# Cross attention in a two-layer Perceiver kernel: scores on 32 rows per head group, values spread by transfers

### What is the reference?

```python
def _L0_xattn_ref(q, k, v, Wq, bq, Wk, bk, Wv, bv, Wo, bo):
    ...
    qh = (q @ Wq + bq).reshape(B, LQ, HEADS, D_K).transpose(0, 2, 1, 3)
    kh = (k @ Wk + bk).reshape(B, LKV, HEADS, D_K).transpose(0, 2, 1, 3)
    vh = (v @ Wv + bv).reshape(B, LKV, HEADS, D_K).transpose(0, 2, 1, 3)
    scale = 1.0 / np.sqrt(D_K)
    scores = jnp.einsum('bhqd,bhkd->bhqk', qh, kh) * scale
    attn = jax.nn.softmax(scores, axis=-1)
    out = jnp.einsum('bhqk,bhkd->bhqd', attn, vh)
    concat = out.transpose(0, 2, 1, 3).reshape(B, LQ, D_MODEL)
    return concat @ Wo + bo
...
    x = x + _L0_xattn_ref(_layernorm(x, axis=-1), ctx_512, ctx_512, L0_xattn_Wq, L0_xattn_bq, L0_xattn_Wk, L0_xattn_bk, L0_xattn_Wv, L0_xattn_bv, L0_xattn_Wo, L0_xattn_bo)
...
    x = x + _L1_xattn_ref(_layernorm(x, axis=-1), ctx_512, L1_xattn_Wq, L1_xattn_Wkv, L1_xattn_Wo)
```

### What was edited?

The scores of a head group are contracted over the 32 rows of that group alone (the heads of a group are now neighbours), two groups at a time, each group on its own 32 rows of the array and into its own bank. The masked query operand shrinks from 2048 to 512 columns per tile. The projections are plain fp32 without a split; two sequences lie on the two halves of the partitions. The values are made with the context as the weights operand, straight in the layout of the weighing (32 context rows by channels), copied out of PSUM once, and spread over `VB` by four transfers per pair of sequences; so `VB` is read with a stride of 64 elements. The 257th context row is folded into the weighing's accumulation, and the value bias is added to `x` once. VectorE's order is now maximum, transposition of the step before, maximum, transposition; the weighing is two steps behind the scores, and TensorE issues it between the two score pairs. The host side permutes weights and context to match.

```diff
-        self.whi, self.wlo = sb("whi", [P, 3, D], F32R), sb("wlo", [P, 3, D], F32R)
-        self.ctx_raw = sb("ctx_raw", [P, BT, KVP])
-        self.ctx_hl = [sb(f"ctx_hl{n}", [P, BT, KVP], F32R) for n in range(2)]
-        self.VB = [sb(f"vb{n}", [P, BT * 256 // 32, J, G, DH]) for n in range(2)]
-        self.zero = sb("zero", [P, 1])
+        sb = lambda n, sh: cx.enter_context(nc.sbuf_tensor(f"cross_{n}", sh, F32))
+        self.ctx = [sb(f"ctx{n}", [P, 2, KVP]) for n in range(2)]
+        self.VB = [sb(f"vb{n}", [P, 2, J, DH, KB * 2 * G]) for n in range(2)]
...
+def load_context(sp, s, B, W, t, p):
+
+    wait(sp, s["ctx_loaded"], 16 * t)
+    wait(sp, s["v_mm"], 2 * (t - 1))
+    sp.dma_start(B.ctx[p][:, :, :], W["ctx"][:, bass.ds(2 * t, 2), :]).then_inc(s["ctx_loaded"], 16)
...
-        qbd = [sb(f"qbd{n}", [P, BT, J * G, S]) for n in range(2)]
+        qbd = [sb(f"qbd{n}", [P, BT, J, S]) for n in range(2)]
...
+        pj = ps("pj", [P, 2, 512])
+        by_dim = pj[:, 0, :].rearrange("p (d k c) -> p d k c", d=DH, k=KB)
...
+            def spread_values(t, p, m):
+
+                wait(sp, s["v_spread"], 64 * (2 * t + m))
+                sp.wait_ge(s["v_copied"], 2 * t + m + 1)
+                wait(sp, s["pv_done"], 4 * (t - 2) + 2 * m + 2)
+                for j, r in enumerate(quarter):
+                    sp.dma_start(VB[p][r, m, j].rearrange("p d k -> p (d k)"),
+                                 VS[p][r, m, 0:512]).then_inc(s["v_spread"], 16)
+            load_context(sp, s, B, W, 1, 1)
+            for t in range(T):
+                spread_values(t, t % 2, 0)
+                spread_values(t, t % 2, 1)
+                if t + 2 < T:
+                    load_context(sp, s, B, W, t + 2, t % 2)
...
                 wait(pool, s["pair_scored"], 8 * (t - 1))
                 nc.gpsimd.tensor_tensor(
-                    qbd[p][:, b, :, :],
-                    QT[:, ds(P * t + S * b, S)].unsqueeze(1).broadcast_to([P, J * G, S]),
-                    con["qmask"].unsqueeze(2).broadcast_to([P, J * G, S]), ALU.mult).then_inc(s["qbd_ready"], 1)
-
...
+                    qbd[p][:, :, :, :],
+                    QT[:, ds(P * t, P)].rearrange("p (b q) -> p b q", b=BT).unsqueeze(2).broadcast_to([P, BT, J, S]),
+                    con["qmask"].unsqueeze(1).unsqueeze(3).broadcast_to([P, BT, J, S]),
+                    ALU.mult).then_inc(s["qbd_ready"], 1)
+
+            pool.wait_ge(s["q_ready"], 1)
+            queries(0, 0)
...
                 for b in range(BT):
                     n = 4 * t + b
                     q = b % 2
-                    wait(pool, s["rl_done"], n - 1)
-
...
+                    wait(pool, s["pv_done"], n - 1)
                     pool.wait_ge(s["exp_done"], 4 * n + 4)
+                    pool.wait_ge(s["v_copied"], 2 * t + b // 2 + 1)
+                    at = 512 + P * (b % 2)
                     nc.gpsimd.tensor_tensor(
-                        spread[q][:, 0], con["rowmask"].rearrange("p (j g d) -> p j (g d)", j=J, g=G),
-                        probs[q][:, :, KV - 1:KV].broadcast_to([P, J, G * DH]), ALU.mult).then_inc(s["spread_ready"], 1)
+                        spread[q][:, 0], VS[p][:, b // 2, at:at + P].rearrange("p (g c) -> p g c", g=G),
+                        probs[q][:, :, KV - 1:KV].broadcast_to([P, G, J * DH]), ALU.mult).then_inc(s["spread_ready"], 1)
                     pool.wait_ge(s["rsum_ready"], n + 1)
-                    pool.wait_ge(s["spread_ready"], 2 * n + 1)
                     nc.gpsimd.tensor_tensor(
-                        spread[q][:, 1], con["rowmask"].rearrange("p (j g d) -> p j (g d)", j=J, g=G),
-                        rsum[q][:, :].unsqueeze(2).broadcast_to([P, J, G * DH]), ALU.mult).then_inc(s["spread_ready"], 1)
-                    if b == 0 and not first:
-                        pool.wait_ge(s["spread_ready"], 2 * n + 2)
-                        spread_values(t, p, 1)
-                        if not last:
-                            pool.wait_ge(s["v_pool"], 2 * t + 2)
...
+                        spread[q][:, 1], con["rowmask"].rearrange("p (g c) -> p g c", g=G),
+                        rsum[q][:, :].unsqueeze(2).broadcast_to([P, G, J * DH]), ALU.mult).then_inc(s["spread_ready"], 1)
+                    if b == 1 and not last:
+                        if first:
+                            pool.wait_ge(s["q_ready"], 4)
+                        queries(t + 1, 1 - p)
...
+            def key_copies(t, p, m):
 
                 wait(act, s["pair_scored"], 8 * (t - 1))
-                for c in (2 * h, 2 * h + 1):
-                    act.wait_ge(s["k_mm"], 4 * t + c + 1)
-                    nc.scalar.activation(KT[p][:, c, :], pj[c % 2][:, 0:KVP], ACT.Identity,
-                                         bias=bias[:, 1:2] if biased else 0.0).then_inc(s["k_ready"], 1)
-
-            def value_copies(t, p, h):
-
-                wait(act, s["v_turned"], 2 * (t - 1) + h + 1)
-                for c in (2 * h, 2 * h + 1):
-                    act.wait_ge(s["v_mm"], 4 * t + c + 1)
-                    nc.scalar.activation(VT[:, c, :], pj[c % 2][:, 0:256], ACT.Identity,
-                                         bias=bias[:, 2:3] if biased else 0.0).then_inc(s["v_copied"], 1)
-                if h == 1:
-                    wait(act, s["concat_ready"], t - 1)
-                    nc.scalar.activation(v256[p][:, :], pj[1][:, 300:300 + BT], ACT.Identity,
-                                         bias=bias[:, 3:4] if biased else 0.0).then_inc(s["v256_ready"], 1)
-
-            def spread_values(t, p, h, quadrants=ACT_QUADS):
-
-                wait(act, s["pv_done"], 4 * (t - 1))
-                act.wait_ge(s["v_turned"], 2 * t + h + 1)
-                for g in quadrants:
-                    r = slice(32 * g, 32 * g + 32)
-                    nc.scalar.copy(VB[p][r, 2 * h * KB:2 * (h + 1) * KB, :, g, :].rearrange("p k j d -> p (k j) d"),
-                                          VS[r, 2 * h * KB:2 * (h + 1) * KB, :].rearrange("p k (j d) -> p (k j) d", j=J)
-                                   ).then_inc(s["v_act"], 1)
-
+                act.wait_ge(s["k_mm"], 2 * t + m + 1)
+                nc.scalar.activation(KT[p][:, 2 * m:2 * m + 2, 0:KV], pj[:, :, 0:KV], ACT.Identity,
+                                     bias=bias[:, 1:2] if biased else 0.0).then_inc(s["k_ready"], 1)
+
+            def value_copies(t, p, m):
+
+                wait(act, s["spread_ready"], 2 * (4 * (t - 2) + 2 * m + 2))
+                wait(act, s["v_spread"], 64 * (2 * (t - 2) + m + 1))
+                act.wait_ge(s["v_mm"], 2 * t + m + 1)
+                nc.scalar.copy(VS[p][:, m, :], pj[:, :, :].rearrange("p a n -> p (a n)")[:, 0:768]
+                               ).then_inc(s["v_copied"], 1)
...
+            def sums_out(t, p):
+                act.wait_ge(s["pv_done"], 4 * t + 4)
+                wait(act, s["concat_ready"], t)
+                nc.scalar.copy(rsum_cols[:, :], oacc_rsum[p]).then_inc(s["rsum_copied"], 1)
...
                     if not last:
-                        (key_copies if b % 2 else value_copies)(t + 1, 1 - p, b // 2)
-
-                    quadrants = ACT_QUADS[2:] if b % 2 else ACT_QUADS[:2]
-                    if b >= 2 and not last:
-                        spread_values(t + 1, 1 - p, 0, quadrants)
-                    if b < 2 and not first:
-                        spread_values(t, p, 1, quadrants)
+                        (value_copies if b % 2 else key_copies)(t + 1, 1 - p, b // 2)
...
+                nc.vector.tensor_tensor(cc[:, :], oacc_v[p], rsum_cols[:, :], ALU.mult).then_inc(s["concat_ready"], 1)
...
                 for b in range(BT):
                     n = 4 * t + b
-                    if b == 0:
-                        wait(dve, s["x_updated"], t - 1)
-                    if not (b == 0 and first):
-                        second_half(n - 1, 1 - b % 2)
+                    begins = b == 0 and first
                     maximum(n, b % 2, 0)
+                    if not begins:
+                        turn(n - 1, 1 - b % 2, 0)
                     maximum(n, b % 2, 1)
-                    turn(n, b % 2, 0)
-                    if b == 1 and not first:
+                    if not begins:
+                        turn(n - 1, 1 - b % 2, 1)
+                        inverse(n - 1, 1 - b % 2)
+                    if b == 3 and not first:
                         finish(t - 1, 1 - p)
-                    if b == 2 and not first:
-                        update(t - 1, 1 - p)
-                    if b == 0 and not (isinstance(t, int) and t < 2):
+                    if b == 0 and not early(t, 2):
+                        update(t - 2, p)
...
-            def project(t, p, h, what):
-
-                pe.wait_ge(s["ctx_split"], 2 * t + 2)
-                for c in (2 * h, 2 * h + 1):
-
-                    if what == 0:
-                        pe.wait_ge(s["v_copied"], 4 * t + c + 1)
-                        if c == 3:
```

(163 more changed lines are left out.)

208 lines of the change are left out of this document (52 added, 156 removed).

### Where does the old version spend its time?

The page is one execution under the profiler, slowest core; times in us unless marked ns, Lnnn a source line. Parts: engine busy times, 40 slices in busy tenths (PEclk is TensorE's granted clock), DMA queues, the critical chain, the costliest instruction groups (busy, mean ns, idle before and its releaser), DMA issues. The chain is left out here.

```text
span 1197.8 us, 38794 instructions
## 1 busy us (share of the span) xinstructions
PE 973.7 (81%) x13804; PEld 830.2 (69%) x13805; DVE 850.5 (71%) x1875; ACT 635.5 (53%) x2008; POOL 651.2 (54%) x702
## 2 busy tenths in 40 slices
PE   3799999987799999969698589999999744529983
PEld 2677778776688888855498378877887533519872
DVE  6678787777788888865364768878888756375544
ACT  2788888986323322314241378888888521304330
POOL 4888888884211111112474388888888223017773
PEclk9899999999899999987799699999999767559997
DMA  7110111100300000001012511110110000101124
GB/s 231 37 37 21 35 35 35 35 18 3 158 1 1 0 0 0 0 1 36 13 50 70 213 38 39 36 35 25 28 35 19 3 1 0 36 7 47 50 48 131
DMA packets 24375, 48.15 MB, mean 40 GB/s; under 512 B 4656, under 2 KB 16432, under 8 KB 23664
## 3 DMA queue, kind: packets, MB, share of 16 engines
q1 hardware_dynamic: 20336, 39.08, 11.0%
q0 software_dynamic: 3968, 8.13, 2.7%
HBM read 39.99 MB, written 7.21 MB: 39 GB/s over the span
## 5 line engine op out<-in xcount | busy, mean ns | idle before, releaser
L428 ACT ACTIVATE x_probs<-x_sc,x_nmax 128x257 f32<-128x257 f32 x512 | 236.0, 474 | 66.4 <-DVE x_nmax L495 63.8
L572 PE MATMUL x_sc<-x_kt,x_qbd 128*128 128x257 f32 x1024 | 252.1, 390 | 4.1 <-ACT x_probs L428 2.6
L503 DVE STREAM_TRANSPOSE x_probsT<-x_probs 128x512 f32<-128x512 f32 x256 | 179.5, 701 | 83.1 <-ACT x_probs L428 80.0
L572 PEld LDWEIGHTS x_sc<-x_kt,x_qbd 128*128 128x128 f32 x1024 | 179.1, 191 | 38.9 <-ACT x_probs L428 13.9
L495 DVE TENSOR_REDUCE x_nmax<-x_sc 128x2 f32<-128x514 f32 x256 | 164.7, 673 | 22.0 <-PE x_sc L572 21.2
L307 POOL TENSOR_TENSOR x_qbd<-x_qt,consts 128x512 f32<-128x512 f32 x128 | 136.1, 1063 | 43.5 <-DVE x_qt L449 11.4
L408 ACT COPY cross_vb<-x_vs 32x512 f32<-32x512 f32 x192 | 117.3, 611 | 3.2
L591 PE MATMUL x_oacc<-x_probsT,cross_vb 128*32 128x32 f32 x8192 | 98.0, 199 | 11.7 <-DVE x_probsT L503 10.8
L428 ACT ACTIVATION_READ_ACCUMULATOR x_probs<-x_sc,x_nmax 128x1 f32 x512 | 103.8, 203 | 0.0
L558 PE MATMUL x_pj<-cross_ctx_hl,cross_whi 128*128 128x258 f32 x256 | 81.7, 340 | 25.9 <-POOL cross_ctx_hl L204 23.9
L1190 POOL DMA_INDIRECT f_rows<-inbox,source x62 | 62.9, 1014 | 70.2 <-POOLq L926 48.4
(11 more groups left out here) (219 smaller groups left out, 2059.5 us busy)
## 6 DMA issues: line engine op xcount, KB each, us to landing
cross_ctx_raw<-in_ctx SPq DMA_DIRECT2D x64, 258.0 KB, 3.8
w<-in_f_w SPq DMA_DIRECT2D x1, 3456.0 KB, 13.0
w<-in_f_w SPq DMA_DIRECT2D x1, 3072.0 KB, 10.1
inbox<-rows SPq DMA_DIRECT2D x2, 1024.0 KB, 5.1
rows<-f_outbox SPq DMA_DIRECT2D x8, 256.0 KB, 4.3
w<-in_f_w SPq DMA_DIRECT2D x1, 1728.0 KB, 18.7
a_wqkv<-in_a_wqkv SPq DMA_DIRECT2D x1, 1536.0 KB, 8.9
w<-in_f_w SPq DMA_DIRECT2D x1, 1536.0 KB, 13.3
```

The costliest lines, as they stand in the source:

```text
L428: nc.scalar.activation(probs[q][:, j, :], sc[j // 2][:, j % 2, 0:KV], ACT.Exp, bias=nmax[q][:, j:j + 1], accum_out=sums[q][:, j:j + 1]).th ...
L503: nc.vector.transpose(probsT[q][:, 2 * h:2 * h + 2, :], probs[q][:, 2 * h:2 * h + 2, 0:256]).then_inc(s["p_transposed"], 1)
L572: last = nc.tensor.matmul(sc[j // 2][:, j % 2, 0:KV], qbd[p][:, b, G * j:G * (j + 1), :], KT[p][:, b, 0:KV], start=True, stop=True)
```

### How long did it take before?

| what | value |
|---|---|
| time, median of 3 runs | 1198.49 us (1192.74 to 1199.49) |
| span of the profiled execution | 1197.8 us |
| mean granted TensorE clock of the span | 0.910 |
| PE (TensorE) busy | 973.7 us (81%) |
| VectorE busy | 850.5 us (71%) |
| ScalarE busy | 635.5 us (53%) |
| GpSimd busy | 651.2 us (54%) |

### Did it help?

Slower: a run takes 14.0% more time than it did.

The changed kernel took 1363.33 us (median of 4 runs, 1357.29 to 1369.41) against 1196.17 us before: a ratio of 1.1404, 95% interval 1.1355 to 1.1453. It was forecast to be faster and is 14% slower. The profiled execution of after took 1369.41 us with a span of 1367.5 us and a mean granted clock of 0.847 (before: 0.910).

What follows compares the result with a forecast made beforehand. The prediction took VectorE as the floor at 3.0 us per step, TensorE close behind and coupled: 3.3 us, saving 0.65 to 0.7 us on 128 steps, about 85 us, plus a few at each start: 1110 us, range 1075 to 1160.

Steps and rivals of the forecast that it cites:

- The step that failed first: In the cross attentions, VectorE becomes the floor at 3.0 us per step, with TensorE close behind.
- the coupling: Single-buffered score banks couple VectorE and TensorE; with VectorE's floor at 3.0 us, 3.3 us per step was expected.
- said to matter no longer: GpSimd's load per step in the cross attentions falls below 2 us and no longer matters.
- the forecast gave it 2.5 to 3.2: TensorE's work in the cross attentions, near 2.5 to 3.2 us per step, switches of array shape included.
- A term was mis-sized: the weighing: TensorE's weighing in the cross attentions: 64 instructions of 32 columns in 0.76 us per step.
- the way to be slower: No score overlap, and value matmuls or strided reads at half rate: TensorE 4.3 us per step, about 1235 us; slower 0.05.
- the 1.0 of the forecast: Score matmuls of a pair run side by side on TensorE: about 1.0 us per step instead of 1.98.
- The likeliest case: The whole kernel takes 1110 us, range 1075 to 1160 us; chance of being faster 0.93.

### Why was the prediction wrong?

**The main cause is a closed chain of waits that the order of TensorE's work makes, with the slow weighing as a member of it.** The change puts the weighing of two steps back between the two score pairs of a step. The weighing needs the inverse sums, which GpSimd spreads from a reciprocal that VectorE makes only after the second maximum of the following step; and the second score pair stands behind the weighing in TensorE's queue. So second maximum, transposition, reciprocal, inverse sums, weighing, second score pair and second maximum form a closed chain. In the changed kernel one round of it took 4.62 us at full clock, against the 4.0 us of a whole step before, and no engine had to be full for that. Moving the weighing behind the second score pair, and nothing else, took the changed kernel from 1363.3 to 1270.9 us: 92 of the 167 us lost, more than any other single edit gave back. The order alone did not make a step at full clock longer than before: with 32 neighbouring weights read instead (the wrong values, but a weighing of normal length) the same round took 3.57 us. In a kernel with such reads and a smaller loop body the same move gave 117 us, from 1245.0 to 1127.5 us, against 1196.8 before; there wider row products had made the round 3.99 us, so a part of the 117 us is due to them.

**The step that failed first** was that the engine with the most busy time paces the stage: VectorE at 3.0 us per step, with 0.3 us added for the coupling. The sum was one of busy times and no chain was followed across engines. VectorE waited 227 us for scores in the changed kernel. GpSimd, which was said to matter no longer, is a link of the chain with its inverse sums. With the order mended and the other two costs gone, a step took 3.55 us and TensorE was busy 28.9 of 30 us, about 3.4 us per step, where the forecast gave it 2.5 to 3.2. VectorE was busy 22.9 of the 30 us and still waited for scores, so even then it did not set the pace.

**A term was mis-sized: the weighing.** It was taken over at 0.76 us. Strided reads at half the assumed rate stood only in the way to be slower, and even that, 1.5 us, is less than what was measured. With the 32 weights of a matmul 64 elements apart it takes 1.84 us, and what overlaps it is stretched: transpositions of 0.70 us to as much as 2.35 us. Reading neighbours instead took the changed kernel to 1295.5 us (68 us less), and a distance of 65 elements, which keeps the results, to 1304.2 us (59 us less). The strided reads put into the kernel before made it 107 us slower, 1195.1 to 1301.8 us. This cost and the chain are not added: the slow weighing is a member of the chain. Nor is 68 us its whole weight: at full clock the neighbouring reads took 1.0 us off a step, by medians over two steps, but TensorE then idled more and stood at the lower clock for 236 us.

**A cost was not seen: instructions.** Many small matmuls were priced by their duration alone. They bring the loop body from 1382 to 2081 instructions, and then TensorE fetches them anew in every pass, with 3.4 to 4.0 us at each of ten branches back. Unrolling the loop took the changed kernel to 1311.5 us (52 us less). With neighbouring reads the unrolled loop stopped 51 times at a 256th instruction, 61 us in all, about as much as branches and stops took with the loop (62 us). So both edits together gave 1295.4 us and no more than the reads alone. With neighbouring reads and a body of 1505 instructions it was 1245.0 us; that kernel made its values (three blocks of four wrong) and its row products with fewer, wider matmuls, so the 50 us are not the price of the instructions alone. The same body unrolled took 1250.0 us, with no such stop.

**The clock amplified it.** It stood at the lower level for 218 us of the two stages, 10 us before. A step took 4.8 us at full clock, by medians over two steps. Steps wholly at the lower level took about 5.6 us, and pairs of steps mostly at it 6.2 us each, waits at branches included. So by estimate those 218 us cost 30 to 50 us of the 167. The low level came with idle TensorE: it was 66 us with the branches gone, 86 us with only the order changed, 236 us with neighbouring reads alone, and 14 us with the chain, the reads and the instructions all mended. No run held the clock and changed the rest, so this share is not shown by itself.

**What was right.** The score matmuls of a pair do run side by side: a pair takes 0.70 us at full clock, where the four matmuls of a step took 1.98 us before. That is 1.4 us per step, though, not the 1.0 of the forecast. GpSimd's load fell as said, from 651 to 414 us busy. The likeliest case, 1110 us, is near the 1127.5 us that nearly the same work took with order, reads and instructions in hand, but that is in part luck. TensorE was busier and VectorE less busy than the forecast had it, and that kernel makes wrong values; that a right one reaches this time is not shown.

**What stays open.** The 167 us are not divided exactly, since the costs overlap: single edits gave 92 us (order), 68 (reads) and 52 (loop unrolled). The mended order with neighbouring reads and the full 2081 instructions was not run, so what the instructions cost in a kernel without the chain isn't known. Nor was the mended order run with a distance of 65, the two edits that keep the results. Why a distance of 64 slows the other engines is not shown. And no run tested what the changes of array shape cost: the weight loads stood 0.33 us before many of them, in the fastest kernel too.

### What carries over to other kernels?

When an in-order engine gets work of another step between two parts of this step, follow what that work waits for, engine by engine, until you are back at the part behind it: if the round is closed, its length is the least length of a step, however idle the engines are. Take the duration of a matmul over from a trace only with the layout of its weights, and look at what the other engines do meanwhile; here a distance of 64 fp32 elements slowed them all, and one of 65 did not. Count the instructions in a loop body as well as their durations when a change makes many small ones of a few large ones.

### What did the runs show of the hardware?

- Weights 64 fp32 elements apart: 64 matmul instructions of 32 columns took 1.84 us instead of 0.76; 65 apart, 1.22 us. Only the distance of 64 slowed VectorE, ScalarE and GpSimd meanwhile (transposition of 0.70 us up to 2.35 us, exponentials of 0.47 us up to 1.84 us, query product of 1.05 us to a median of 2.28 us; at 65 the longest were 0.71, 0.51 and 1.05 us). The Trainium skill, page "SBUF — State Buffer", section "Door 1: The DMA port swizzle", says that each access that crosses to a new line of 16 bytes pays a penalty. The 65-element run agrees, with 0.46 us per step; what 64 adds to it isn't on that page.
- A loop of 2081 TensorE instructions was fetched anew in each pass and its branch took 3.4 to 4.0 us; loops of 1382 and 1505 were not, and took 0.21 us. Stops in dense stretches came whole multiples of 256 instructions apart. The Trainium skill, page "Runtime: NRT & Kernel Launch", section "Instruction fetch mechanics", gives TensorE room for 2048 instructions, refilled in blocks of 256; the traces agree with both. It calls the fetch hidden behind the issue of instructions, which these traces contradict where a step issues 260 in about 4.8 us; at 188 in about 4.5 us they show no such stop.
